# Expert input of a peer-routed feed-forward normalised tile by tile, its Gelu products computed per tile, and tile 0 weighed by GpSimd from a copy of its sums

**Profiler page.** How to read it: one execution, slowest core, us unless ns; L and a number is a source line. 1 busy time by engine, 2 the same in 40 slices (tenths; PEclk the granted TensorE clock), 3 DMA queues, 4 the chain that set the end, 5 groups by cost and what they waited for, 6 DMA issues and landing times.

```text
span 78.9 us, 1988 instructions; the slowest of 8 cores (78.5 to 78.9 us)
## 1 busy us (share of the span) xinstructions
PE 68.4 (87%) x547; PEld 55.9 (71%) x551; DVE 59.6 (76%) x278; ACT 46.7 (59%) x85; POOL 32.0 (41%) x45
## 2 busy tenths in 40 slices
PE   1999899899898998986893978999869999999970
PEld 1988688797697884665771635576628979999960
DVE  1463649888779885765899879976799899979640
ACT  0706456798789127366679888856999989000000
POOL 4535400060000021100299999999549924800000
DMA  0739898993000000000000000000000000001001
GB/s 0 221 93 223 242 217 235 310 278 117 7 0 8 0 0 0 0 4 0 0 0 0 8 0 4 4 0 0 0 0 8 0 0 0 0 0 37 0 0 33
DMA packets 5408, 4.05 MB, mean 51 GB/s; under 512 B 277, under 2 KB 5014, under 8 KB 5398
## 3 DMA queue, kind: packets, MB, share of 16 engines
q1 hardware_dynamic: 5110, 3.80, 17.9%
q10 hardware_dynamic: 288, 0.13, 0.6%
HBM read 3.80 MB, written 0.13 MB: 50 GB/s over the span
## 4 chain that ended last, share of the span: by engine, by line
PE 57%; issue 13%; DVE 11%; ACT 8%; POOL 4%; another core or an unknown queue 1%; DVEq 1%; ACTq 0%; POOLq 0%
PE work L701 9%; PE summed L701 7%; PE summed L421 6%; PE ring L685 3%; PE ring L688 3%; PE ring L715 2%; PE summed L715 2%; PE work L730 2%; DVE top L1319 2%; DVE hh L1235 2%; ACT weight L799 1%; ACT mask L999 1%; PE ring L641 1%; DVE xs L1127 1%; PE work L466 1%
## 5 line engine op out<-in xcount | busy, mean ns | idle before, releaser
L378 POOL TENSOR_TENSOR weight<-sim 128x1024 f32<-128x1024 f32 x6 | 11.3, 1910 | 0.0
L799 ACT ACTIVATE weight<-ring 128x1024 f32<-128x1024 f32 x8 | 8.0, 1017 | 1.9 <-PE ring L688 1.8
L1383 DVE SCALAR_TENSOR_TENSOR weight<-ring,theta,weight 128x1024 f32<-128x1024 f32 x6 | 7.6, 1281 | 1.3 <-ACT weight L799 1.2
L701 PEld LDWEIGHTS summed<-ident,weight 128*128 128x128 f32 x64 | 7.3, 141 | 1.5 <-issue 0.6
L394 POOL TENSOR_TENSOR weight<-weight,mask 128x1024 f32<-128x1024 f32 x3 | 7.2, 2403 | 2.6 <-ACT mask L1005 2.6
L701 PE MATMUL summed<-ident,weight 128*128 128x128 f32 x64 | 8.0, 273 | 0.1
L701 PE MATMUL work<-ident,weight 128*128 128x128 f32 x64 | 7.3, 273 | 0.0
L701 PEld LDWEIGHTS work<-ident,weight 128*128 128x128 f32 x64 | 7.1, 141 | 0.0
L421 PE MATMUL summed<-warm_in 128*128 128x128 bf16 x51 | 5.5, 283 | 1.6 <-DVE warm_in L1052 1.6
L329 POOL TENSOR_TENSOR rstd<-var_eps,mhalf 128x1 f32<-128x1 f32 x2 | 1.2, 605 | 13.1 <-DVE var_eps L1100 13.1
L1383 DVE SCALAR_TENSOR_TENSOR weight<-weight,theta 128x512 f32<-128x512 f32 (+1 forms) x7 | 6.5, 972 | 0.0
(11 more groups left out here) (235 smaller groups left out, 174.7 us busy)
## 6 DMA issues: line engine op xcount, KB each, us to landing
wq_in<-in_L_ffn_wq SPq DMA_DIRECT2D x2, 512.0 KB, 9.2
down_in<-in_L_ffn_expert_down SPq DMA_DIRECT2D x1, 512.0 KB, 11.4
up<-in_L_ffn_expert_up SPq DMA_DIRECT2D x1, 512.0 KB, 11.9
ffn_in<-in_L_ffn_w_gate SPq DMA_DIRECT2D x1, 256.0 KB, 5.6
ffn_in<-in_L_ffn_w_up SPq DMA_DIRECT2D x1, 256.0 KB, 5.9
ffn_in<-in_L_ffn_w_down SPq DMA_DIRECT2D x1, 256.0 KB, 6.0
keys_in<-in_L_ffn_keys SPq DMA_DIRECT2D x1, 256.0 KB, 6.2
xin<-in_x SPq DMA_DIRECT2D x1, 128.0 KB, 2.8
```

The source lines that it names most:

```text
L378: tt(weight[:, u, :].rearrange("p (i j) -> p i j", j=NK), half[:, 0, :].unsqueeze(2).broadcast_to([P, NK, NK]), half[:, 1, :].unsqueeze(1) ...
L701: last = mm(sums[t][:, c, :], weight[:, u, c * P:(c + 1) * P], ident[:], start=(at == 0 and c % 4 == 0), stop=(at == HEADS - 1 and c % 4 = ...
L799: cp = lambda o, i: nc.scalar.activation(o, i, ACT.Copy)
L1383: stt(w[:, cols], source[:, cols], theta[:, t, h:h + 1], w[:, cols], ALU.is_ge, ALU.mult).then_inc(selected, 1)
```

**Timings so far.**

| what | value |
|---|---|
| time, median of 3 runs | 81.03 us (80.96 to 81.29) |
| profiled execution, its own time | 80.81 us |
| its span | 78.9 us (cores 78.5 to 78.9) |
| TensorE matmul busy | 68.4 us, 87% |
| VectorE busy | 59.6 us, 76% |
| ScalarE busy | 46.7 us, 59% |
| GpSimd busy | 32.0 us, 41% |
| masked unit on GpSimd, 128x1024 f32 | 2403 ns each |
| copy of a unit on ScalarE, 128x1024 f32 | 1017 ns each |

**Computes.**

```python
inv = jax.lax.rsqrt(jnp.mean(x * x, axis=-1, keepdims=True) + EPS)   # x is layernormed
x_norm = x * inv * norm_w
q = (x_norm @ wq).reshape(B, T, HEADS, 2, DIM_KEY)                   # 8 heads
sim = jnp.einsum('bthpd,hkpd->pbthk', q, keys)                       # 2 x 32 scores a head
s1, i1 = jax.lax.top_k(sim[0], K)                                    # K = 16
s2, i2 = jax.lax.top_k(sim[1], K)
all_scores = (s1[..., :, None] + s2[..., None, :]).reshape(B, T, HEADS, K * K)
final_scores, pk = jax.lax.top_k(all_scores, K)
final_idx = jnp.take_along_axis(all_idx, pk, axis=-1)                # among 1024 experts
hidden = jnp.einsum('btd,bthkd->bthk', x_norm, expert_down[final_idx])
hidden = jax.nn.gelu(hidden, approximate=False) * jax.nn.relu(final_scores)
out = jnp.einsum('bthk,bthkd->btd', hidden, expert_up[final_idx])
x = x + jnp.tanh(g_ffn[1]) * out
```

**Patch.** The expert input is normalised by tile: statistics, reciprocal root, centring, turning and scaling each run for tile 0 and then for tile 1. The products with expert_down are computed for all 1024 experts of one tile at a time, in the PSUM tile `summed`, ahead of the first `sum_head`; ScalarE's Gelu reads 128x1024 twice where it read 128x512 four times, and the load of its table stands earlier. The PSUM slots of units 2 to 7 and the places of the turned scores change, and with them the order of pairs, sums and reads; `above_of(0)` and `sign_of(0)` stand between the reads of units 5, 6 and 7. Unit 15 is selected and summed right after unit 14. Tile 0 is no longer weighed by VectorE from PSUM: ScalarE copies `summed` to SBUF (`read_summed`), and GpSimd multiplies the copy (`weigh_first`). Some matmuls that only keep TensorE busy (`keep_warm`) go.

```diff
@@ -34,8 +34,8 @@
 LAST_HALVES = ((13, 0), (9, 0), (13, 1), (9, 1))
-SELECTS = tuple((u, 0) for u in (2, 3, 4, 5, 6, 7, 14, 10, 11, 15, 12)) + LAST_HALVES
-SUM_ORDER = ((2, 3, 4, 5, 6, 7, 0, 1), (14, 10, 11, 15, 8, 12, 13, 9))
+SELECTS = tuple((u, 0) for u in (2, 3, 4, 5, 6, 7, 14, 15, 10, 11, 12)) + LAST_HALVES
+SUM_ORDER = ((2, 3, 4, 5, 6, 7, 0, 1), (14, 15, 10, 11, 12, 8, 13, 9))
@@ -103,10 +103,9 @@
         turned_xn = ring[1][:, 512:512 + SEQ]
-        turned_split = [flat_summed.bitcast(BF16), ring[0][:].bitcast(BF16)]
-        slots = {u: (work[:], ring[1][:], ring[0][:])[i % 3] for i, u in enumerate(range(2, 8))}
-        slots.update({12: ring[1][:], 13: ring[0][:], 14: ring[1][:], 15: ring[0][:]})
-        unit_banks = [flat_summed[:, 0:512], flat_summed[:, 512:1024], bank[0], bank[1]]
+        turned_split = [ring[0][:].bitcast(BF16), ring[1][:, 512:NE].bitcast(BF16)]
+        slots = {2: work[:], 3: ring[0][:], 4: work[:], 5: ring[1][:], 6: ring[0][:], 7: work[:],
+                 12: ring[1][:], 13: ring[0][:], 14: ring[1][:], 15: ring[0][:]}
         projected = [summed[:, 0, :], ring[0][:, 0:P]]
@@ -208,6 +207,7 @@
         minus_theta = sb("minus_theta", [P, T, HEADS])
+        summed_sb = sb("summed_sb", [P, EC, P])
         gw = sb("gw", [P, T, EC, P])
@@ -320,12 +320,12 @@
-                pool.wait_ge(ln_eps_added, nth + 1 if nth < 2 else T + 3)
+                pool.wait_ge(ln_eps_added, nth + 1)
                 tt(rstd[:], var_eps[:], mhalf[:], ALU.pow).then_inc(rstd_ready, 1)
-            def rstd_of_tile(t):
-                pool.wait_ge(ln_eps_added, t + 3)
+            def rstd_of_tile(layer, t):
+                pool.wait_ge(ln_eps_added, layer * T + t + 3)
                 tt(rstd[:, t:t + 1], var_eps[:, t:t + 1], mhalf[:, t:t + 1], ALU.pow).then_inc(rstd_ready, 1)
@@ -336,12 +336,12 @@
-            def normalise():
-                pool.wait_ge(rstd_ready, T + 3)
-                tt(xhat[:], xs[:], mv[:, :, 0:1].broadcast_to([P, T, P]), ALU.subtract).then_inc(xn_centred, 1)
-                pool.wait_ge(xn_centred, 1)
-                tt(xhat[:], xhat[:], rstd[:].unsqueeze(2).broadcast_to([P, T, P]), ALU.mult).then_inc(xhat_ready, 1)
+            def normalise(t):
+                pool.wait_ge(rstd_ready, T + t + 3)
+                tt(xhat[:, t, :], xs[:, t, :], mv[:, t, 0:1].broadcast_to([P, P]), ALU.subtract).then_inc(xn_centred, 1)
+                pool.wait_ge(xn_centred, t + 1)
+                tt(xhat[:, t, :], xhat[:, t, :], rstd[:, t:t + 1].broadcast_to([P, P]), ALU.mult).then_inc(xhat_ready, 1)
@@ -386,16 +386,24 @@
             for t in range(T):
-                rstd_of_tile(t)
+                rstd_of_tile(0, t)
             def masked(u):
...
+            def weigh_first():
+                pool.wait_ge(summed_read, 1)
+                pool.wait_ge(hidden_ready, 1)
+                tt(gw[:, 0], summed_sb[:], hidden[:, :, 0:P], ALU.mult).then_inc(gw_first_ready, 1)
+            rstd_of_tile(1, 0)
+            normalise(0)
             candidates(0)
-            rstd_of(3)
-            normalise()
+            rstd_of_tile(1, 1)
+            normalise(1)
             tail_candidates(0)
@@ -405,10 +413,11 @@
             pairs(10)
+            masked(0)
+            tail_candidates(1)
+            masked(1)
             pairs(11)
-            tail_candidates(1)
-            masked(0)
-            masked(1)
+            weigh_first()
             masked(8)
@@ -711,24 +720,22 @@
-                        pe.wait_ge(gw_ready, 1 if t == 0 else 2 + c // 2)
+                        pe.wait_ge(gw_first_ready if t == 0 else gw_ready, 1 if t == 0 else 1 + c // 2)
                     last = mm(projected[t], gw[:, t, c, :], up[:, c, :], start=(c == 0), stop=(c == EC - 1))
...
-            def turn_xn():
-                pe.wait_ge(xhat_ready, 2)
-                for t in range(T):
-                    last = turn(turned_xn[:, t * P:(t + 1) * P], xhat[:, t, :], ident[:])
-                last.then_inc(xn_turned, 1)
-            def hidden_units(n):
-                if n == 0:
-                    pe.wait_ge(xnT_ready, 1)
-                for k in range(2):
-                    c = 2 * n + k
-                    last = mm(unit_banks[n][:, k * SEQ:(k + 1) * SEQ], downT[:, c * P:(c + 1) * P], xnT[:],
-                              start=True, stop=True)
+            def turn_xn(t):
+                pe.wait_ge(xhat_ready, t + 2)
+                turn(turned_xn[:, t * P:(t + 1) * P], xhat[:, t, :], ident[:]).then_inc(xn_turned, 1)
+            def hidden_units(t, j):
+                pe.wait_ge(xnT_ready, t + 1)
+                if t == 1:
+                    pe.wait_ge(hidden_ready, 1)
+                for c in range(j * EC // 2, (j + 1) * EC // 2):
+                    last = mm(summed[:, c, :], downT[:, c * P:(c + 1) * P], xnT[:, t * P:(t + 1) * P], start=True,
+                              stop=True)
                 last.then_inc(hidden_mm, 1)
@@ -736,60 +743,58 @@
             less(0, sim_hm[:, 0, :, 0, :], sim_hi_ready, rest_mm)
-            keep_warm(8, spare_value)
+            keep_warm(8, spare_sum)
             turn_xs(1, 1)
+            turn_xn(0)
             less(0, sim_hm[:, 0, :, 1, :], mid_ready, low_mm)
-            keep_warm(5, spare_value)
+            keep_warm(4, spare_sum)
             pe.wait_ge(xsT_ready, T + 2)
             mm(second_sim, xsT[:, 1, P:2 * P], w_sim[:], start=True, stop=True).then_inc(sim_mm, 1)
+            hidden_units(0, 0)
             turn_split(0)
-            keep_warm(14, spare_value)
+            hidden_units(0, 1)
             less(1, sim_hm[:, 1, :, 0, :], sim_hi_ready, rest_mm)
-            turn_xn()
             pe.wait_ge(pick_const, 3)
             pe.wait_ge(up_in, 16)
-            keep_warm(6, ring[0][:, 0:P])
             pairs(2)
+            turn_xn(1)
+            pairs(3)
+            hidden_units(1, 0)
             less(1, sim_hm[:, 1, :, 1, :], mid_ready, low_mm)
-            hidden_units(0)
+            hidden_units(1, 1)
             turn_split(1)
-            pairs(3)
+            pe.wait_ge(selected, chosen(2))
+            pairs(4)
             pe.wait_ge(splitT_ready, 2)
-            pairs(4)
-            hidden_units(1)
-            pe.wait_ge(selected, chosen(2))
             pairs(5)
+            pe.wait_ge(selected, chosen(3))
+            pairs(6)
             pe.wait_ge(hidden_ready, 2)
             sum_head(2)
-            pe.wait_ge(selected, chosen(3))
-            pairs(6)
-            sum_head(3)
             pe.wait_ge(selected, chosen(4))
             pairs(7)
+            sum_head(3)
+            pe.wait_ge(selected, chosen(5))
+            pairs(12)
             sum_head(4)
             pe.wait_ge(selected, chosen(6))
-            pairs(12)
+            pairs(13)
             sum_head(5)
-            pe.wait_ge(selected, chosen(7))
-            pairs(13)
             pe.wait_ge(pairs_read, pe_units.index(12) + 1)
             pairs(14)
-            hidden_units(2)
-            hidden_units(3)
             sum_head(6)
-            sum_head(7)
             pe.wait_ge(pairs_read, pe_units.index(13) + 1)
             pairs(15)
+            sum_head(7)
             sum_head(0)
             sum_head(1)
-            pe.wait_ge(hidden_ready, EC // 2)
             sum_head(14)
+            sum_head(15)
             sum_head(10)
+            project_out(0)
             sum_head(11)
-            project_out(0)
-            sum_head(15)
+            sum_head(12)
             sum_head(8)
-            sum_head(12)
             for u, part in LAST_HALVES:
@@ -963,10 +968,14 @@
-            def hidden_units(n):
-                act.wait_ge(hidden_mm, n + 1)
-                nc.scalar.activation(hidden[:, 2 * n:2 * n + 2, :].rearrange("p c t -> p (c t)"), unit_banks[n],
-                                     ACT.Gelu).then_inc(hidden_ready, 1)
+            def hidden_units(t):
+                act.wait_ge(hidden_mm, 2 * t + 2)
+                nc.scalar.activation(hidden[:, :, t * P:(t + 1) * P], summed[:], ACT.Gelu).then_inc(hidden_ready, 1)
+            def read_summed():
+                act.wait_ge(head_summed, HEADS)
+                cp(summed_sb[:], summed[:]).then_inc(summed_read, 1)
@@ -978,9 +987,10 @@
-            def normalised():
-                act.wait_ge(xn_turned, 1)
-                nc.scalar.activation(xnT[:], turned_xn, ACT.Copy, scale=norm_col[:, 0:1]).then_inc(xnT_ready, 1)
+            def normalised(t):
+                act.wait_ge(xn_turned, t + 1)
+                nc.scalar.activation(xnT[:, t * P:(t + 1) * P], turned_xn[:, t * P:(t + 1) * P], ACT.Copy,
+                                     scale=norm_col[:, 0:1]).then_inc(xnT_ready, 1)
@@ -1008,39 +1018,39 @@
             turned_xs(1, 1)
+            normalised(0)
+            load_table(ACT.Gelu)
             low_of(0)
...
             read_split(0)
-            load_table(ACT.Gelu)
-            normalised()
+            hidden_units(0)
```

(58 more changed lines are left out.)

**Outcome.** Slower: a run takes 3.9% more time than it did.

The change made the kernel slower: 84.25 us (84.12 to 84.47, 4 runs) against 81.16 us (80.96 to 81.56), a ratio of 1.0393 (95% interval 1.0352 to 1.0434), 3.1 us. The profiled execution took 84.20 us, its span is 82.5 us on the slowest core and 82.1 us on the fastest.

What follows compares the result with a forecast made beforehand. TensorE was taken to set the end, so the first projection's start counts, limited by its wait for VectorE. 1.2 us minus 0.3 us of delay gave some 0.9 us gained: 80.1 us, range 79.3 to 81.3.

Steps and rivals of the forecast that it cites:

- TensorE was to run without a gap: On TensorE, first projection, sums and second projection take 8.00 us without a gap (68.58 to 76.58 us); the change leaves that work.
- GpSimd's multiplication of tile 0: In the late stretch, GpSimd takes about 2.4 us for it, estimated finished by 66 to 67 us, just in time.
- Mask work ahead of the read of unit 7: On ScalarE, unit 0's masks (about 1.1 us twice) precede that read; waits absorb most, leaving 0.1 to 0.5 us of delay.
- counter-case: ScalarE's longer queue delays unit 7 by some 1.8 us, tile 1's chain slides, time 81.6 us; chance of slower 0.14.
- Moving 1.73 us of Gelu products off the late stretch: On TensorE, the late two blocks' products move before the first sums, taking up to 1.73 us off ahead of the first projection.
- The bound: TensorE waits for VectorE: tile 1's threshold at 62.73 us, three selects, one sum; projection at about 67.4 us, 1.2 us earlier.

**Why the prediction was wrong.**

The prediction was 80.1 us, 0.9 us faster; measured were 84.25 us, 3.1 us slower. A select is VectorE's instruction that keeps the pair sums of one unit (one head of one tile) at or above its threshold.

**Main cause, not foreseen: VectorE's selects and GpSimd's multiplications blocked each other, 2.3 us.** The change put a second GpSimd multiplication with SBUF operands into the late stretch, delayed the one of unit 8 behind it, and moved unit 15's select, which reads PSUM, ahead, so that just the selects that read SBUF met GpSimd. Selects of units 11 and 12 took 3.38 and 3.37 us instead of 1.28 us, GpSimd's instructions 3.16 and 3.33 us instead of 2.36 us. With one operand of these selects taken from PSUM and all else as in the changed kernel, they took 1.28 us, GpSimd 2.38 and 2.35 us, and the kernel 81.98 us. The three units' weights were another unit's there, the work was the same. The Trainium skill says this in "SBUF — State Buffer", section "SBUF: two separate sides": a VectorE instruction with two SBUF inputs and a GpSimd instruction that reads SBUF take a shared port pair as an exclusive lock for the whole instruction, and whoever comes second is blocked. The trace agrees: each blocked select ended 1.1 us after GpSimd's instruction ended. The profile before gave hardly a warning: there GpSimd's last multiplication (66.28 to 68.74 us) ran beside two VectorE instructions that read PSUM (the weighing and unit 15's select) and took 2.46 us, against 2.37 us for an undisturbed one.

**TensorE was to run without a gap from the first projection on, 8.00 us as before.** This step failed. From the start of the first projection to the end of the second it took 8.14 us before and 10.24 us in the changed kernel, since the selects that feed its sums were late; TensorE waited 1.48 us for unit 12's. The work was the same, its feed was not. With one operand of the selects taken from PSUM, the stretch took 77.74 - 69.18 = 8.56 us.

**GpSimd's multiplication of tile 0 was to be finished by 66 to 67 us, just in time.** This step failed too, and is the second cause, some 0.7 us. It started at 66.46 us and ended at 69.62 us. The prediction gave no working for its 66 to 67 us, and had no term for the copy. Before, the last sum of tile 0 ended at 65.97 us:

```profile
64.22 1.75 PE summed L701 x16
```

Less 1.73 us for the Gelu products, and with a copy of 1.02 us and a multiplication of 2.40 us behind it, that makes 67.7 us, an estimate from the profile before that is already later than foretold. In the changed kernel the copy then started only at 65.23 us. The sums of tile 0 stand behind unit 14's and 15's pair sums on TensorE, and these wait until ScalarE has read unit 12, which now comes behind unit 1's two mask instructions: a wait of 1.6 us, where it was 0.6 us before. With one operand of the selects taken from PSUM, reading unit 12 ahead of those masks moved the copy from 65.43 to 64.67 us and the time from 81.98 to 81.29 us, 1.0035 times that of the kernel before.

**Mask work ahead of the read of unit 7 was to delay VectorE by 0.1 to 0.5 us.** The mechanism was right, the size was not: the read started 0.91 us later (54.48 to 55.39 us) and the threshold 0.90 us later (62.56 to 63.46 us; medians over the cores: 1.1 us for both). Nor did waits absorb most of it. With unit 0's masks put behind the reads of units 6 and 7, core 0 read unit 7 at 53.66 us instead of 55.35 us, so the masks cost it 1.7 us, and the rest of the change had brought it 0.8 us forward. The prediction's own counter-case, 1.8 us of such delay and 81.6 us, was the same mechanism larger, and not what made the kernel slow. With tile 0 weighed by VectorE again and the old order of units, this delay stayed (threshold at 63.69 us) and the kernel took 81.41 us, 1.0034 times the kernel before.

**Moving 1.73 us of Gelu products off the late stretch was to bring the first projection from 68.58 us to about 67.4 us, less the delay above.** Not realised in any run. The bound was well chosen: threshold, three selects, one sum. It was met in the run with one operand of the selects in PSUM and unit 12 read ahead of the masks of unit 1, where the projection started at 68.71 us without waiting for GpSimd. But the threshold stood at 63.73 us there against 62.56 us before, so the bound had moved by 1.2 us (1.1 us in the median over the cores), nearly the whole of the gain.

**What to carry to other kernels.**

Before handing an elementwise multiplication to GpSimd, look at what VectorE runs in the same microseconds: if it reads two operands from SBUF, the two instructions run one after the other and both engines pay; if one operand comes from PSUM, they overlap. So place GpSimd's SBUF work beside VectorE's PSUM reads, and count the whole chain to the start of the moved work (here sum, copy, multiplication) and not only its duration. A stretch of the profile that "runs without a gap" says nothing of a changed kernel whose feeders slow down.

**What the runs showed of the hardware.**

- Where VectorE's two operands lie decides it, not the amount of data: the same select of 128x1024 f32 beside the same GpSimd instruction took 1.28 us with one operand in PSUM and 3.37 to 3.38 us with both in SBUF. In the changed kernel ScalarE ran two masks of the same size beside both engines (66.50 and 67.74 us) at 1.15 and 1.06 us, as it did elsewhere.
- With unit 0's masks behind the reads of units 6 and 7, TensorE's granted clock fell to 0.50 (1.2 GHz of 2.4) behind a wait of 2.3 us, on five of eight cores and not on the other three in the same execution: core 1 waited 2.32 us and fell, core 0 waited 2.35 us and kept 1.00. On those five cores the span was 1.2 to 2.4 us longer than on the three. With matmuls run in that wait, all eight cores kept 1.00 there, and five fell behind the next wait, of 2.1 us; why one core falls and another does not stays open. The changed kernel itself had TensorE waits of 1.60, 1.15 and 1.48 us and kept a mean of at least 0.998 on all cores in its profiled execution.
